# Row maxima rounded by a max, a tiled front, and an opening with masks made by engines

## The diff under test

The rounding of the row maxima, a copy with a change of type before, becomes a reduction by max over one element. In the opening the masked copies of chunk 0 are made by engines: VectorE and ScalarE multiply the rows by a column of zeros and ones, and two of the eight copies stay with DMAs. VectorE normalises chunk 0 and adds the rows of chunk 0, in place of ScalarE and GpSimd; TensorE multiplies zeros at three places (11, 6 and 6 matmuls of 512 columns). The moments of tiles 8 to 11 and the clearing of the third value buffer move behind the first row maximum. The last half chunk of the attention goes tile by tile, in banks of its own; the largest normalised value of the last four tiles is worked out from the largest and smallest of the residual, its mean and its deviation, and the values themselves are normalised after it. In the first product all groups but the first two take two chunks, and VectorE scales or rounds three chunks instead of five, GpSimd the others.

```diff
-    UP = [(0, 1, 0), (1, 1, 0)] + [(0, 2, m) for m in range(1, MC)] + [(f, n, m) for f, n in ((2, 2), (4, 4)) for m in range(MC)]
-    BY_DVE = 5
-    UP_BANK = [0, 1, 2, 4, 6, 0, 2, 4, 6, 0, 4, 0, 4]
-    UP_FREE = [0, 0, 0, 0, 0, 2, 3, 4, 5, 7, 9, 10, 11]
+    UP = [(0, 1, 0), (1, 1, 0)] + [(0, 2, m) for m in range(1, MC)] + [(f, 2, m) for f in (2, 4, 6) for m in range(MC)]
+    BY_DVE = 3
+    UP_BANK = [0, 1] + [2 * (k % 4) for k in range(1, len(UP) - 1)]
+    UP_FREE = [0, 0, 0, 0, 0] + [k - 3 for k in range(5, len(UP))]
...
-            sp.wait_ge(masks_zeroed, 4)
-            place(K, 0)
-            load_x(NCH - 2)
-            load_c(NCH - 2)
-            place(Q, 0)
-            load_x(NCH - 1)
-            load_c(NCH - 1)
+            sp.wait_ge(masks_zeroed, 3)
+            place(Q, 0, (2, 3))
+            for c in range(4, NCH):
+                load_x(c)
+                load_c(c)
...
+            def warm(count, b):
+                for _ in range(count):
+                    nc.tensor.matmul(bank[b].rearrange("p (x n) -> p x n", x=4), zeros[:, :],
+                                     zeros[:, :].unsqueeze(1).broadcast_to((P, 4, P)), start=True, stop=True, skip_group_check=True)
+
+            pe.wait_ge(zeros_ready, 1)
+            warm(WARM[0], 7)
...
+                    warm(WARM[2], 4)
+                    turn_x(1, 4, 0)
+                    turn_x(1, 4, 1)
...
+            def weigh_last(t, b):
+                if t == 0:
+                    pe.wait_ge(exp_done, 2 * NH)
+                    pe.wait_ge(att_ready, NH - 1)
+                for j in range(PAIRS):
+                    for e in range(2):
+                        mm = nc.tensor.matmul(bank[b][e * SEQ:(e + 1) * SEQ, j * VC:(j + 1) * VC],
+                                              probs[(NH - 1) % 2][:, j // 2, j % 2, t, e, :],
+                                              v_blk[(NCH - 1) % 3][:, HB + 2 * t + e, j, :],
+                                              start=True, stop=True, skip_group_check=True)
+                mm.then_inc(pv_done, 1)
+
+            def turn_att_last(t, b):
+                pe.wait_ge(att_ready, NH + t)
+                nc.tensor.transpose(bank[b][:, 0:P], att[(NH - 1) % 2][:, t, :], id_sb).then_inc(attT_psum, 1)
+
+            def combine_last(t, b):
+                pe.wait_ge(attT_copied, NH + t)
+                if t == 0:
+                    pe.wait_ge(res_ready, NH - 1)
+                nc.tensor.matmul(bank[b][:, P:2 * P], attT[(NH - 1) % 2][:, t, :], w_o, start=True, stop=True,
+                                 skip_group_check=True).then_inc(wo_done, 1)
+
+            weigh_last(0, 6)
+            weigh_last(1, 0)
+            turn_att_last(0, 5)
+            turn_att_last(1, 1)
+            combine_last(0, 7)
+            combine_last(1, 2)
...
-            normalise(0, range(TPC))
+            def mask(n, l):
+                act.wait_ge(rows_ready[n], 1)
+                nc.scalar.activation(masked[n][0][:, l, :], rows[n][0][:, :], ACT.Copy,
+                                     scale=lanes[:, l:l + 1]).then_inc(mask_placed[n][0], 16)
+
             act.wait_ge(early_loaded, 16)
+            take_x(0, 3)
             bias_turned(K, 0)
-            take_x(0, 3)
+            nc.scalar.activation(id_bf[:, :], id_sb, ACT.Copy).then_inc(consts_ready, 1)
             bias_turned(Q, 0)
-            normalise(1, range(TPC))
-            nc.scalar.activation(id_bf[:, :], id_sb, ACT.Copy).then_inc(consts_ready, 1)
             act.wait_ge(mid_loaded, 16)
             nc.scalar.activation(sel_bf[:, :, :].rearrange("p x k -> p (x k)"), param("sel"), ACT.Copy).then_inc(consts_ready, 1)
+            mask(K, 2)
+            mask(K, 3)
+            mask(Q, 0)
+            mask(Q, 1)
+            normalise(1, range(TPC))
+            place_v(0, 6)
+            bias_turned(K, 1)
             take_x(1, 4)
-            bias_turned(K, 1)
-            place_v(0, 6)
...
+            by_sine(K, 0)
+            by_sine(Q, 0)
...
+                    moments_of(2)
...
-            for c in range(2, BY_DVE + 1):
+            scale_x(2)
+            scale_x(3)
+            round_x(3)
+            for c in (4, 6):
                 scale_x(c)
-            round_x(BY_DVE)
-            scale_x(BY_DVE + 1)
-            scale_x(BY_DVE + 2)
-            round_x(BY_DVE + 1)
-            round_x(BY_DVE + 2)
+                scale_x(c + 1)
+                round_x(c)
+                round_x(c + 1)
...
+            def first_rows(n):
+                dve.wait_ge(roped_cos[n], 1)
+                dve.wait_ge(roped_sin[n], 1)
+                nc.vector.tensor_tensor(rows[n][0][:, :], by_cos[n][:, :], by_sin[n][:, :], ALU.add).then_inc(rows_ready[n], 1)
+
+            def mask(n, l):
+                dve.wait_ge(rows_ready[n], 1)
+                nc.vector.tensor_scalar(masked[n][0][:, l, :], rows[n][0][:, :], lanes[:, l:l + 1], None,
+                                        ALU.mult).then_inc(mask_placed[n][0], 16)
+
+            def normalise_first():
+                dve.wait_ge(rstd1_ready, 1)
+                for t in range(TPC):
+                    nc.vector.tensor_scalar(xn[0][:, t, :], res[:, t, :], mv1[:, t, 0:1], rstd1[:, t:t + 1],
+                                            ALU.subtract, ALU.mult).then_inc(xn_ready, 1)
...
-                nc.vector.tensor_copy(nmx_parts[i % 2][:, :, 0:8], nmx[i % 2][:, :, :]).then_inc(hi_done, 1)
+                nc.vector.tensor_reduce(nmx_parts[i % 2][:, :, 0:8], nmx[i % 2][:, :, :].unsqueeze(3), X, ALU.max).then_inc(hi_done, 1)
...
+            moments(0, 4)
             zero_v(1)
-            moments(0, 4)
+            normalise_first()
             dve.wait_ge(early_loaded, 16)
             rope(K, 0, 5)
             moments(4, 4)
             rope(Q, 0, 0)
+            first_rows(K)
+            mask(K, 0)
+            mask(K, 1)
+            first_rows(Q)
             rope(K, 1, 5)
             dve.wait_ge(mid_loaded, 16)
             nc.vector.tensor_scalar(bv_bc[:, :], id_sb, 0.0, bv_sb, ALU.mult, ALU.add).then_inc(bvbc_ready, 1)
-            moments(8, 4)
-            zero_v(2)
...
+                    moments(8, 4)
+                    zero_v(2)
...
+            def extremes(i):
+                cols, n = slice(2 * (i - NH + 2), 2 * (i - NH + 3)), 5 * (i - NH + 2)
+                both = res[:, 2 * i:2 * i + 2, :]
+                mean = mv2[:, 2 * i:2 * i + 2, 0]
+                nc.vector.tensor_reduce(highest[:, cols], both, X, ALU.max).then_inc(extremes_found, 1)
+                nc.vector.tensor_reduce(lowest[:, cols], both, X, ALU.min).then_inc(extremes_found, 1)
+                dve.wait_ge(stats2_ready, 2 * i + 2)
+                dve.wait_ge(extremes_found, n + 2)
+                nc.vector.tensor_tensor(above[:, cols], highest[:, cols], mean, ALU.subtract).then_inc(extremes_found, 1)
+                nc.vector.tensor_tensor(below[:, cols], mean, lowest[:, cols], ALU.subtract).then_inc(extremes_found, 1)
+                dve.wait_ge(extremes_found, n + 4)
+                nc.vector.tensor_tensor(farthest[:, cols], above[:, cols], below[:, cols], ALU.max).then_inc(extremes_found, 1)
+
+            def largest_of(i):
+                first = 2 * (i - NH + 2)
                 dve.wait_ge(rstd2_ready, i + 1)
-                for t in (2 * i, 2 * i + 1):
+                dve.wait_ge(extremes_found, 5 * (i - NH + 3))
+                nc.vector.tensor_tensor(amax[:, NH - 2 + first:NH + first], farthest[:, first:first + 2],
+                                        rstd2[:, 2 * i:2 * i + 2], ALU.mult).then_inc(scale_step, 1)
...
             residual(NH - 2)
-            divide(NH - 1)
-            copy_attT(NH - 1)
             moments2_of(NH - 2)
+            extremes(NH - 2)
+            divide_last(0, 6)
+            divide_last(1, 0)
             largest_x(NH - 3)
-            normalise_last(NH - 2)
-            residual(NH - 1)
-            moments2_of(NH - 1)
-            normalise_last(NH - 1)
+            largest_of(NH - 2)
+            residual_last(0, 7)
+            residual_last(1, 2)
+            moments_last(0)
+            moments_last(1)
+            extremes(NH - 1)
+            largest_of(NH - 1)
 
             dve.wait_ge(scale_step, NH)
             nc.vector.tensor_reduce(amax1[:, :], amax[:, :], X, ALU.max).then_inc(amax_ready, 1)
+            normalise_last()
...
+            round_x(2)
             for k in range(len(UP)):
                 largest_h(k)
-                if k == 0:
-                    round_x(2)
-                elif k == 1:
-                    round_x(3)
-                elif k == 4:
-                    round_x(4)
```

More of the change, by code:

```diff
@@ L28 @@
 SCALE = float(HD) ** -0.5
+WARM = (11, 6, 6)
 EARLY = {"ident": P, "wk": P, "wq": P, "bk": 1, "bks": 1, "bq": 1, "bqs": 1,
-         "cos": SEQ, "sin": SEQ, "wv": P}
+         "cos": SEQ, "sin": SEQ, "lanes": 4, "wv": P}
 MID = {"wo": P, "bv": 1, "bo": P, "sel": 4 * P}
@@ L80, in build @@
```

(121 more changed lines are left out.)

20 lines of the change are left out of this document (5 added, 15 removed).

## The program it belongs to

```python
q, k, v = proj(layernorm(x), Wq, bq), proj(ctx, Wk, bk), proj(ctx, Wv, bv)   # 16 heads of 8
q = q * cos + rotate_half(q) * sin
k = k * cos + rotate_half(k) * sin
attn_w = softmax(q @ k.T / sqrt(8))                 # per sequence and head, 64 x 64
x = x + (attn_w @ v) @ Wo.T + bo

def quant(x):                                       # one scale for the whole tensor
    scale = max(max(abs(x)), 1e-6) / 127
    return round(x / scale), scale
h = gelu(qlinear(layernorm(x), w1, b1))             # 128 -> 512, inputs and weights quantized
x = x + qlinear(h, w2, b2)                          # 512 -> 128
```

## The kernel as it stood

| what | value |
|---|---|
| time, median of 3 runs | 205.54 us (204.82 to 206.09) |
| the profiled execution | 205.01 us, span 203.2 us |
| busy: TensorE, VectorE, ScalarE, GpSimd | 158.9, 167.9, 130.2, 98.3 us |
| mean granted TensorE clock | 0.929 of full speed |
| rounding of the row maxima, 16 times: shortest, median, longest | 181, 360, 1158 ns |
| VectorE waiting for scores before a row maximum | 9.8 us in 13 waits |
| first scores (TensorE) start | 17.88 us |
| sum of the query rows of chunk 0 (GpSimd) | 16.52 to 17.78 us |
| wait of TensorE for GpSimd's rounded input, first product | 2.97 us at 168.23 us |
| end of the last maximum of the hidden layer | 181.12 us |

### Its profile

One profiled execution on the slowest core, in us unless ns is written; L12 is line 12 of the kernel. 1 busy time (PEld: TensorE's weight loads), 2 busy tenths in 40 slices (PEclk: granted clock), 3 DMA queues, 4 the chain that ended last, 5 costly groups with the idle time before them and its releaser, 6 DMA issues. The chain is left out here.

```text
span 203.2 us, 8179 instructions
## 1 busy us (share of the span) xinstructions
PE 158.9 (78%) x3459; PEld 110.2 (54%) x3460; DVE 167.9 (83%) x400; ACT 130.2 (64%) x188; POOL 98.3 (48%) x154
## 2 busy tenths in 40 slices
PE   0686679998899999999989999989853557356953
PEld 0244456776677767767767677667731212024751
DVE  6369657889999999998998899995955797988995
ACT  8529375395577666747757737735732897909990
POOL 8389641684765855857758448304211690000000
PEclk9999999999999999999999999999996586955698
DMA  5994721011011010010110110100000000000255
GB/s 167 288 329 167 212 94 46 16 44 56 3 55 52 6 56 29 29 42 29 42 42 16 56 45 16 60 3 3 3 0 0 2 0 0 0 0 29 78 154 155
DMA packets 13172, 12.32 MB, mean 61 GB/s; under 512 B 1488, under 2 KB 9680, under 8 KB 13136
## 3 DMA queue, kind: packets, MB, share of 16 engines
q1 hardware_dynamic: 13136, 11.81, 18.0%
HBM read 5.51 MB, written 2.10 MB: 37 GB/s over the span
## 5 line engine op out<-in xcount | busy, mean ns | idle before, releaser
L756 DVE TENSOR_REDUCE nmx<-banks 128x16 f32<-128x1024 f32 x32 | 37.7, 1219 | 9.8 <-PE banks L320 9.8
L579 ACT ACTIVATE hidden<-banks 128x1024 f32<-128x1024 f32 x32 | 31.0, 1021 | 11.1 <-PE banks L352 11.1
L366 PEld LDWEIGHTS banks<-v_blk,hidden 128*64 128x64 f32 x1024 | 31.2, 138 | 6.0 <-issue 5.8
L366 PE MATMUL banks<-v_blk,hidden 128*64 128x18 f32 x1024 | 32.7, 212 | 0.0
L333 PE MATMUL banks<-hidden,rows_k 32*64 32x128 f32 x1024 | 22.4, 280 | 4.3 <-DVE nmx L756 3.5
L672 POOL TENSOR_SCALAR var<-mv 128x2 f32<-128x2 f32 x16 | 3.6, 223 | 44.4 <-DVE mv L794 44.4
L320 PE MATMUL banks<-hidden,rows_q 32*64 32x256 f32 x512 | 18.9, 387 | 3.0 <-ACT hidden L579 1.7
L924 DVE TENSOR_REDUCE hmax<-hidden 128x1 f32<-128x1024 f32 (+2 forms) x13 | 18.3, 1453 | 2.5 <-ACT hidden L602 2.5
L333 PEld LDWEIGHTS banks<-hidden,rows_k 32*64 32x64 f32 x1024 | 15.1, 131 | 8.1 <-issue 5.1
L575 ACT ACTIVATE mT<-banks 128x128 bf16<-128x128 f32 x16 | 4.4, 278 | 22.8 <-PE banks L344 22.8
L621 ACT ACTIVATE hidden<-hidden,magic_sb,inv_h 128x2048 f32<-128x2048 f32 (+1 forms) x9 | 15.4, 1796 | 4.8 <-DVE inv_h L942 4.8
(11 more groups left out here) (120 smaller groups left out, 347.4 us busy)
## 6 DMA issues: line engine op xcount, KB each, us to landing
res<-in_x SPq DMA_DIRECT2D x8, 256.0 KB, 5.3
hidden<-in_ctxT SPq DMA_DIRECT2D x8, 256.0 KB, 6.0
hidden<-rows_k SPq DMA_DIRECT2D x32, 64.0 KB, 2.3
hidden<-rows_q SPq DMA_DIRECT2D x32, 64.0 KB, 1.9
out<-res SPq DMA_DIRECT2D x6, 256.0 KB, 2.2
late_sb<-in_late SPq DMA_DIRECT2D x1, 578.0 KB, 5.8
out<-res SPq DMA_DIRECT2D x4, 128.0 KB, 1.8
mid_sb<-in_mid SPq DMA_DIRECT2D x1, 384.5 KB, 6.8
```

The source lines that it names most:

```text
L366: mm = nc.tensor.matmul(bank[6][e * SEQ:(e + 1) * SEQ, (t * PAIRS + j) * VC:(t * PAIRS + j + 1) * VC], probs[i % 2][:, j // 2, j % 2, t, e ...
L579: nc.scalar.activation(probs[i % 2][:, g:g + 2, :, :, :, :].rearrange("p g s t e q -> p (g s t e q)"), scores[:, g:g + 2, :].rearrange("p ...
L756: nc.vector.tensor_reduce(nmx[i % 2][:, g:g + 2, :].rearrange("p g x -> p (g x)"), scores[:, g:g + 2, :].rearrange("p g (x k) -> p (g x) k ...
```

## Measured

Change in run time: -3.9%.

The changed kernel took 198.09 us in the median of four executions (196.32 to 200.93) against 205.62 us before: 0.961 of the time, 95% interval 0.955 to 0.967. The ratio leaves out the execution of 200.93 us, which is in the slow one of the kernel's two states. The profiled execution is the fastest of the four: 196.32 us with a span of 194.5 us, against 205.01 and 203.2 us before.

A forecast was written before the change was run, and what follows sets the result against it. One loop from scores to scores binds the 16 rounds, VectorE the first product; opening 1.5, rounds 2.3, attention's end 3.4 and first product 2.0 us off 205.5 give 196.3 us, range 192.8 to 199.8.

The forecast's parts named there:

- the end of the attention: Last weighing to the scale's reciprocal: tile by tile, maxima from the residual, 11.6 us becomes about 8.2, gaining 3.4 us.
- the steady rounds: The 16 attention rounds: one loop from scores to scores binds; only long roundings count, gaining 2.3 us.
- the first product: Reciprocal to last hidden maximum: in pairs of chunks VectorE bounds, 23.4 us becomes about 21.4, gaining 2.0 us.
- The opening: Start to first row maximum: 19.29 becomes near 17.1, 2.2 us less 0.7 coming back in round 0, gaining 1.5 us.
- GpSimd would keep ahead: First product: in pairs of chunks GpSimd's rounded inputs stay ahead, where TensorE had waited 2.97 us; part of the 2.0.
- The term: The first product's gain: about 21.4 us from reciprocal to last hidden maximum instead of 23.4, 2.0 us.
- The rounding: Row maxima in the rounds: turned scores hide about half a microsecond, only longer roundings count; 2.3 us, not 5.6.
- The strongest way to a slower end: Masks held up beside GpSimd, moved work delaying rounds, small tail instructions eating its gain: near 208 us; slower 0.03.

The follow-up runs named there:

- the new front: Kernel before with only the last half chunk tile by tile, maxima from the residual, first product in pairs of chunks: 201.50 us, ratio 0.981.

## Review

### Why the prediction was right

The forecast was 196.3 us in a range of 192.8 to 199.8; measured were 198.09 us, and 196.32 in the profiled execution, the fastest of four, which the stages below come from. The main cause is that four stages on one chain became shorter: of the span's 8.7 us, 3.2 come from the end of the attention, 2.9 from the steady rounds, 1.3 from the first product, and 1.3 are what is left at round 2 of an opening that had won 3.1 us by the first row maximum. The forecast had 3.4, 2.3, 2.0 and 1.5. Put into the kernel before by itself, the new front took 201.50 us and the new opening 201.49, against 205.17.

The end of the attention and the first product. The prediction laid the chain out tile by tile and came to 8.2 us from the last weighing to the scale's reciprocal; it was 8.35. Behind it, it said that VectorE would bound the first product, with 21.4 us to the last hidden maximum; it was 22.11. VectorE did bound it: its maxima run for 16.99 us without a gap from 155.37 us on. The prediction also said that GpSimd would keep ahead, and it did not quite: TensorE still waited 2.5 us for GpSimd's rounded inputs, against 2.97 before, but that did not hold VectorE up. The term was mis-sized at the start, where VectorE waits 0.17, 0.33 and 0.59 us for the first GELUs.

The opening. The prediction let the first row maximum start near 17.1 us and let 0.7 us of the moved work come back in round 0. It started at 16.17, round 0 became shorter, not longer, and 2.97 us were lost in round 1 instead. That the net came out near the forecast (1.3 against 1.5 us) is chance. The cause of the loss is the order of the loads: behind 3.4 us in which the DMA engines were full (share 1.04 of their time) TensorE stopped for 1.35 us with nothing to wait for that the profile shows, and its clock fell from full speed to 0.50 behind that. With only the loads of chunks 4 and 5 issued ahead of the masks again, the pause and the low clock were gone, round 1 took 7.67 us instead of 10.64, and the kernel took 193.65 us, 0.945 of before instead of 0.961. With the opening alone put into the kernel before, the pause came behind the same matmul, the 29th of a run of 32 that has no wait within it, and was 2.84 us; only one execution of each kernel has a trace, so how the length varies is open. What TensorE waited for is inferred and not shown: the profile lists a DMA queue of kind "instruction" (28 packets in the changed kernel), and instructions that come late behind loads would look like this, though the pause went on while the DMA engines emptied (share 0.25 from 27.4 to 29 us). The Trainium skill ("Runtime: NRT & Kernel Launch", Instruction fetch mechanics) says that an engine's sequencer fetches its next page of instructions through a DMA queue of its own while it works on the current one, and calls the cost mostly hidden. If the pause is such a fetch, which no run here shows, its 1.35 and 2.84 us were not hidden.

The opening's gain itself has two parts, and the prediction named only one. It counted masks, sums and normalising; the multiplied zeros it did not count at all. With the loads moved, taking the zeros out put the first row maximum from 16.00 to 18.03 us and the time from 193.65 to 195.89 us: about two of the three microseconds by which the first row maximum came earlier are the zeros', because each projection took some 0.9 us less behind them (the first 1.10 us instead of 2.04). The Trainium skill ("TensorE: Matmul & The Clock Gate", The HAM clock gate) says that the throttled clock is the default and that activity releases it, which these durations agree with.

The rounding. Here the prediction's size came near (2.3 us against 2.9) and its reason held only in part, so the agreement is luck. It said that the rounding, a copy held up to 1.16 us, sits on the loop of a round, that TensorE's turned scores hide about half a microsecond of it, and that the max would be worth 2.3 us. What it said of the wait is so: before, the rounds with a copy of 1.15 us took 8.46 us and more, those with one of 0.34 to 0.36 us 7.66 or 7.67, as short as any. The max does take 186 to 188 ns every time, and alone in the kernel before it gave some 1.6 us (203.30 against 205.17). It gave no more because the next VectorE instruction, the one that splits off the low part, then took 0.77 to 0.78 us beside GpSimd's sum instead of 0.19. And in the changed kernel it gives nothing: with the loads moved, the kernel with the copy put back took 193.26 us, against 193.65 with the max, and the copy 180 ns in the median. So the max is not needed for the 2.9 us of the steady rounds. Another edit, which the prediction passed over, gives them without it: the moments of a later chunk are taken earlier in odd rounds, on VectorE and on GpSimd, so GpSimd's sum of the key rows is ending when the copy begins (70.40 us, copy at 70.38, in the kernel before with the opening alone) instead of beginning beside it (70.03 and 70.18, before). That kernel has this edit and keeps the copy, and its rounds 2 to 14 took 100.82 us, in the changed kernel 100.68, before 103.55; the four rounds that follow an odd round 3 to 9 with such moments gave 2.77 us. The edit was not run by itself, and which of its two places does it was not tried; that it is the cause is read from the traces. Both edits act on the same wait: the max alone takes off a part of it, the other order leaves the copy at 0.18 us in each of the rounds 2 to 12, and the max then finds nothing left. The Trainium skill ("SBUF — State Buffer", Who interferes with whom) says that a VectorE copy or cast can need a port pair that GpSimd also uses, that the later one then waits for the whole instruction of the other, and that a reduction never does on this chip. The traces agree: in the kernel before, the copy ends at 71.34 us, with GpSimd's sum at 71.30; with the max alone in that kernel, the reduction took 0.19 us from 55.29 us, in the middle of a sum of GpSimd's from 54.98 to 56.24.

The strongest way to a slower end, masks on VectorE held up beside GpSimd and moved work pushing every round back, came only in a small part: of the two masks one took 1.31 us, begun 0.50 us behind a product of GpSimd's (11.96 to 13.49 us), and the other 0.47, against 0.49 for a scaling of a block of that size elsewhere. The first row maximum was earlier all the same, and the steady rounds were shorter.

### What to carry to other kernels

When work is brought forward, look at what the DMA engines carry just then: loads that were moved back can fill them at a moment where TensorE then pauses with nothing to wait for, and such a pause can cost its clock as well as its length. When an instruction is held up by a neighbour that starts just ahead of it, a form of the instruction that is not held may pass the wait on to the next one; moving the neighbour can remove it. Measure each cure with the other in place before crediting it. A chain that ends in a global maximum was shortened here by working tile by tile and taking the maximum from what is there before the normalising (the two were not tried apart).

### What the runs showed of the hardware

- A pause of TensorE of 1.35 us was followed by 0.50 of the clock from 30 to 32 us and full speed again from 33 us, and cost 2.97 us in all; pauses of 0.69 us (kernel before, 27.14 us) and 0.88 us (without the zeros) were followed by a clock of 1.00 in those traces. The length of the pause alone does not decide it, and the old opening can lose time in this way too: in the kernel before, a wait of 1.75 us in round 0 (up to 21.79 us) was followed by 1.00 as well, but with the new front alone or the max alone put into it, waits of 1.74 and 2.12 us at the same place were followed by 0.50 from 24 to 26 us, and round 0 took 9.46 and 10.51 us instead of 9.27.
- At the start of the kernel the clock row shows 1.00 though a projection takes 2.04 us for what later takes 1.02 to 1.13: by the durations the clock there was at its lower level, which the row does not show.
- A VectorE subtraction of two buffers of 3 x 128 elements took 1.41 us instead of 0.28 when it began 0.01 us behind an addition of GpSimd's, and one of 128 x 32 elements 0.78 instead of 0.19 when it began 0.53 us behind one; a reduction by max of 128 x 32 elements took 0.19 us beside the same addition.
